# A two-layer graph kernel: three buffers for the high halves, three slots in the ring of loaded tiles

**Profile.** How to read it: one execution, slowest core, us unless ns; L and a number is a source line. 1 busy time by engine, 2 the same in 40 slices (tenths; PEclk the granted TensorE clock), 3 DMA queues, 4 the chain that set the end, 5 groups by cost and what they waited for, 6 DMA issues and landing times.

```text
span 1454.3 us, 16488 instructions
## 1 busy us (share of the span) xinstructions
PE 1444.4 (99%) x6530; PEld 1200.0 (83%) x6530; DVE 1047.8 (72%) x761; ACT 889.6 (61%) x725; POOL 83.2 (6%) x135
## 2 busy tenths in 40 slices
PE   9999999999999999999999999999999999999998
PEld 8878888888888888888888888888888888888886
DVE  6898787676574755646464656445988989998998
ACT  7777666556464454535354535335778778777876
POOL 0000000000000000002030303010000000000000
PEclk9999999999999999999999999999999999999999
DMA  9899997787685766757575757567999999999990
GB/s 355 291 354 357 340 376 298 276 341 292 251 331 206 296 241 258 263 207 273 204 285 207 276 195 295 188 255 302 422 420 407 390 395 388 393 403 392 386 379 34
DMA packets 65596, 444.40 MB, mean 306 GB/s; under 512 B 7728, under 2 KB 8368, under 8 KB 13552
## 3 DMA queue, kind: packets, MB, share of 16 engines
q1 hardware_dynamic: 61488, 431.32, 77.6%
q0 software_dynamic: 3600, 11.80, 2.2%
q10 hardware_dynamic: 432, 0.23, 0.1%
HBM read 435.19 MB, written 8.13 MB: 305 GB/s over the span
## 4 chain that ended last, share of the span: by engine, by line
PE 98%; DVE 1%; ACT 1%; DMA 0%; issue 0%; ACTq 0%; DVEq 0%
PE acc L788 25%; PE acc L769 25%; PE acc L770 25%; PE h_ps L788 7%; PE h_ps L769 7%; PE h_ps L770 7%; PE h_ps L693 2%; PE turned L710 1%; DVE adj_lo L621 0%; PE turned L705 0%; DMA w_sb<-w_nodes 0%; ACT adj_hi L463 0%; PE acc L728 0%; ACT L457 0%; PE acc L736 0%
## 5 line engine op out<-in xcount | busy, mean ns | idle before, releaser
L621 DVE TENSOR_TENSOR adj_lo<-ring,adj_hi 128x2048 fp32r<-128x2048 f32 x303 | 693.9, 2291 | 354.7 <-ACT adj_hi L463 353.7
L463 ACT CAST adj_hi<-ring 128x2048 fp32r<-128x2048 f32 x303 | 580.3, 1915 | 472.8 <-PE h_ps L770 274.0
L769 PE MATMUL acc<-adj_hi,h 128*128 128x512 f32 x1020 | 398.2, 390 | 0.2 <-ACT adj_hi L463 0.2
L770 PE MATMUL acc<-adj_hi,h 128*128 128x512 f32 x1020 | 397.2, 389 | 0.0
L788 PE MATMUL acc<-adj_lo,h 128*128 128x512 f32 x1020 | 273.3, 390 | 0.4 <-DVE adj_lo L621 0.4
L621 DVE TENSOR_TENSOR adj_lo<-late_ring,adj_hi 128x2048 fp32r<-128x2048 f32 x103 | 235.8, 2289 | 32.3 <-ACT adj_hi L463 31.5
L769 PE MATMUL acc<-adj_hi,x_hi 128*128 128x512 f32 x604 | 236.5, 392 | 0.0
L463 ACT CAST adj_hi<-late_ring 128x2048 fp32r<-128x2048 f32 x103 | 197.3, 1916 | 63.5 <-PE acc L770 50.3
L770 PE MATMUL acc<-adj_hi,x_lo 128*128 128x512 f32 x604 | 235.1, 389 | 0.0
L788 PEld LDWEIGHTS acc<-adj_lo,h 128*128 128x128 f32 x1020 | 191.0, 188 | 41.8 <-DVE adj_lo L621 2.2
L769 PEld LDWEIGHTS acc<-adj_hi,h 128*128 128x128 f32 x1020 | 191.5, 188 | 39.8 <-ACT adj_hi L463 0.6
(11 more groups left out here) (92 smaller groups left out, 506.7 us busy)
## 6 DMA issues: line engine op xcount, KB each, us to landing
ring<-adj_tiles SPq DMA_DIRECT2D x303, 1024.0 KB, 6.0
late_ring<-adj_tiles SPq DMA_DIRECT2D x103, 1024.0 KB, 7.8
x_cols<-xT SPq DMA_DIRECT2D x16, 256.0 KB, 7.5
partials<-stage POOLq DMA_DIRECT2D x15, 256.0 KB, 3.9
partial_in<-partials POOLq DMA_DIRECT2D x15, 256.0 KB, 7.0
out<-stage POOLq DMA_DIRECT2D x15, 256.0 KB, 6.5
ring<-adj_tiles SPq DMA_DIRECT2D x2, 512.0 KB, 7.3
setup<-lin_WT SPq DMA_DIRECT2D x1, 128.0 KB, 2.3
```

What stands on the lines that cost most here:

```text
L463: nc.scalar.copy(adj_hi[:, p % HI_BUFS, :], raw(slot)).then_inc(hi_made, 1)
L621: nc.vector.tensor_tensor(adj_lo[:, p % LO_BUFS, :], raw(PLACES[p][0]), adj_hi[:, p % HI_BUFS, :].bitcast(F32), ALU.subtract).then_inc(lo_ ...
L769: nc.tensor.matmul(bank_[:, :], feat_hi[:, chunk + k, :], hi, start=(first and k == 0), stop=False)
L770: done = nc.tensor.matmul(bank_[:, :], feat_lo[:, chunk + k, :], hi, start=False, stop=(p == LAST_JOB and k == TILE_CHUNKS - 1))
```

**Starting point.**

| | before |
|---|---|
| median of 3 runs | 1455.38 us (1454.85 to 1460.02) |
| the profiled execution's own time | 1456.1 us |
| its span | 1454.3 us |
| TensorE (PE) busy | 1444.4 us, 99% |
| VectorE (DVE) busy | 1047.8 us, 72% |
| ScalarE (ACT) busy | 889.6 us, 61% |
| HBM traffic over the span | 305 GB/s |

**Task.**

```python
def _L0_gnn_ref(features, adj, neigh_W, lin_W):
    h = features @ neigh_W.T
    deg = adj.sum(axis=1, keepdims=True) + 1.0
    h = adj @ h / deg
    return jnp.concatenate([features, h], axis=-1) @ lin_W.T

def _L1_gnn_ref(X, A_hat, w, W_agg):
    agg = jax.nn.relu(jnp.matmul(jnp.matmul(A_hat, X), W_agg))
    s = jax.nn.sigmoid(w)[:, None]
    return s * agg + (1.0 - s) * X

x = _layernorm(x + _L0_gnn_ref(x, adj, L0_gnn_neigh_W, L0_gnn_lin_W), axis=-1)
x = _layernorm(x + _L1_gnn_ref(x, adj, L1_gnn_w, L1_gnn_W_agg), axis=-1)
```

**Patch.** The number of slots in the ring falls from four to three, and the number of high buffers rises from two to three. The memory that both take together stays the same. The low halves keep two buffers and the late slots stay eight. The order of the tiles, the waits and all instructions are otherwise those of before; which slot a tile goes to, and which earlier tile has to be done with it, follow from the two numbers.

```diff
-RING = 4
+RING = 3
 LATE_SLOTS = 8
-HI_BUFS = 2
+HI_BUFS = 3
 LO_BUFS = 2
```

**Forecast.** The prediction took TensorE to bound the kernel; to 1455 us it added 43 tiles x 0.5 = 21 us and perhaps 5 us for normalization steps and the first row, giving 1481 us, range 1462 to 1508.

**Effect.** The kernel now needs 1.4% more time.

| | before | after |
|---|---|---|
| median | 1455.32 us (4 runs, 1454.85 to 1460.02) | 1477.28 us (4 runs, 1475.2 to 1478.89) |
| ratio, 95% interval | | 1.0143 [1.0123, 1.0162] |
| span of the profiled execution | 1454.3 us | 1474.2 us |
| TensorE busy | 1444.4 us | 1457.4 us |

The kernel became 22 us slower, 1.4%. First come the page's shares of the chain after, then four lines of TensorE's waits (engine, line, what it waited for: us in total, times, longest us) between 60 and 1040 us, the same work as in the earlier trace rows; PEld is its weight load.

What follows compares the result with a forecast made beforehand.

Steps and rivals of the forecast that it cites:

- What bounds the kernel: Whole kernel: TensorE makes 98% of the chain of waits, its only mid-run wait for a cast being 0.2 us.
- The round of a slot: Ring slot in single tiles: load 5.2 us plus 4.35 us is 9.55 us, 3.2 us a tile, 0.5 us over TensorE.
- Where the loss falls: Single tiles of rows 1 to 8 lose 21 us; double tiles lose nothing, the second layer should not feel it.
- The 5 us: VectorE's normalization steps between low halves and the first row with its projections: perhaps 5 us added.
- How many tiles pay: Rows 1 to 8: some seven tiles of slack per stretch, none in row 1; about 43 tiles lose 0.5 us each.
- The third high buffer: ScalarE's casts: no gain from a third buffer, as they finish about a microsecond before TensorE needs them.

**Why the prediction was right, and which of its steps was not.**

The main cause: a ring slot is held while a tile is loaded into it, while ScalarE casts the tile (its high half) and until VectorE has made the tile's low half, about 9.2 us together. TensorE takes 2.72 us for a single tile, one that feeds one sum, so three slots allow 8.16 us. TensorE therefore runs out of tiles in the long stretches of single tiles. The number that shows it: freeing the slot after the cast instead of after the low half, with the same three slots, three high buffers and engine work, brought the time from 1477.3 to 1458.5 us, against 1455.3 us before the change (1456.5 us in the runs beside that experiment).

*What bounds the kernel.* I had said that TensorE does, so that nothing can be gained. Right: TensorE made 98% of the chain before and had next to no waits to give back. Four slots with three high buffers measured 0.9993 [0.9984, 1.0003] of the time before.

*The round of a slot.* I had said that it does not fit into three tile times. Right in kind, and nearly in size. I had put the load at 5.2 us, read from a stretch that mixes tiles which feed one sum with tiles which feed two, and so the round at 9.55 us or 0.5 us too much per tile. In the changed kernel the median load landed in 4.9 us, and the median round measured 9.17 us, 3.06 us a tile, which is 0.34 us too much. The Trainium skill, in the page "SBUF — State Buffer", section "The DMA setup-cost knee", gives a fit of 2 us plus the bytes at 436 GB/s; for this 1 MB tile that is 4.4 us, an estimate from that page, and the medians of the changed kernel, 4.9 us from 110 to 160 us and 4.8 us from 650 to 780 us, lie a little above it.

*Where the loss falls.* I had placed it in rows 1 to 8, of the 16 rows of tiles that the first layer has, counted from 0; these have 15 to 8 single tiles each. Right: these rows hold 19.5 of the 19.9 us between the spans; row 0, the last row and the second layer hold none. The 5 us that I had added for normalization steps and for row 0 were not needed: row 0 did not lose at all, and what the steps cost was not measured apart.

*How many tiles pay.* Mis-sized. I had said that seven single tiles of a row go free (none in row 1) and 43 remain at 0.5 us, 21 us. Against the same tiles before, the excess begins at the fourth or fifth single tile in rows 1, 2, 4, 5 and 6, at the eighth in rows 3 and 8 and at the ninth in row 7. From there to the end of a row's single tiles stand 52 tiles in rows 1 to 8, which lost 19.0 us, 0.37 us each. So more tiles paid, and each paid less: the two errors nearly cancel, which was luck. With the 5 us that did not come, the forecast loss of 26 us is still near the measured 22.

*The third high buffer.* Wrong. I had written that no gain is to be had from a third buffer for the cast tiles, because casts already end a microsecond before TensorE needs them. That holds with four slots. With three slots and only two high buffers the kernel took 1494.0 us, 1.0265 of the time before, so the change as given is a loss of some 38 us for the slot and a return of some 17 us from the buffer. The step that failed is that I looked at the casts only from TensorE's side. The cast also stands in the slot's round: with two high buffers it waits until TensorE has used the high half two tiles back, the low half waits for it, and the slot is held for that time. With the third buffer the casts at the start of a row's single tiles are done up to 10.5 us ahead of TensorE instead of 5.1 us, the third low half of row 3 begins 1 us earlier in the row, and the rows with fewer single tiles keep more of that slack: rows 1 and 2 lost 8.5 us with the buffer and 7.6 us without it, rows 3 to 8 11.0 and 19.6 us, rows 9 to 14 1.0 and 11.3 us. The return of 17 us is measured; the way by which it comes is read from the traces, and no run changed the start of the low half alone.

The Trainium skill, in "Perfetto Trace Analysis", section "Optimization Strategy", says that the same gap repeating on the engine that should be saturated can mean that there is no room for the next tile. The trace of the changed kernel agrees: between 60 and 1040 us TensorE's weight loads waited 39 times for a low half, 18.4 us, and 16 times for a cast, 8.9 us; all these waits stand at single tiles, and 50 of the 55 in rows 1 to 8.

**What to carry to other kernels.**

To size a ring, divide the whole time for which a slot is held, from the start of its load to its last reader, by the time per tile of the engine that sets the pace: here 9.2 us by 2.72 us is 3.4, and four slots took 1455 us, three 1477 us and two 1655 us. Look at the shortest tile time, not at the mean, and take the load's time from a stretch with the same number of loads under way. A buffer further down the chain that looks idle from the pacing engine can still hold a slot back, so ask of every buffer whose release waits for it. When memory is exchanged between two kinds of buffers, measure each half alone: here one half cost 38 us and the other gave back 17, though with four slots it gave nothing.

**What the runs showed of the hardware.**

A load took longer where more of them were under way (averages worked out from issue and landing times). The same 1 MB load landed in 4.8 us (median) with two slots and 1.1 loads under way (110 to 350 us), in 4.9 us in the changed kernel with 1.65 (110 to 160 us), in 6.5 us before the change with 2.2 in that stretch, and in 7.4 us in row 1 (77 to 127 us) with 2.3, when three slots were freed after the cast. The number under way does not settle it alone: with four slots and three high buffers it was 2.3 from 110 to 160 us, and the median load took 6.2 us. The DMA engines' busy share says little of whether loads are late: it was lower (0.90 against 0.96) in the kernel that starved.

In the changed kernel, with waits of 1.2 us at most in the stretches of single tiles, TensorE's granted clock stayed at 1.00. With two slots, where TensorE was idle for about a fifth of the stretch from 110 to 350 us, it was 0.86 to 1.00 by stretches of 20 us: between 110 and 1090 us it fell 17 times to half, 1.2 GHz, for 3.4 us each time. Some of these falls came right after a wait of 1.5 to 2.5 us, but one wait of 2.45 us, which ended at 199.72 us, was followed by none. Matmuls of that kernel, the second one from a tile that began after a wait of 2.39 us:

```profile
254.99 0.39 PE L769 MATMUL acc<-adj_hi,h 128*128 128x512 f32 x1
...
264.39 0.63 PE L769 MATMUL acc<-adj_hi,h 128*128 128x512 f32 x1
```

Part of the two-slot kernel's 198 us may be due to that; it was not taken apart.
